# Turned blocks moved behind the other work of a slot in a fused latent-attention kernel

**Profile.** The page is one execution under the profiler, slowest core; times in us unless marked ns, Lnnn a source line. Parts: engine busy times, 40 slices in busy tenths (PEclk is TensorE's granted clock), DMA queues, the critical chain, the costliest instruction groups (busy, mean ns, idle before and its releaser), DMA issues.

```text
span 856.1 us, 12459 instructions
## 1 busy us (share of the span) xinstructions
PE 773.1 (90%) x4305; PEld 575.3 (67%) x4305; DVE 459.0 (54%) x1077; ACT 448.7 (52%) x1004; POOL 397.5 (46%) x336
## 2 busy tenths in 40 slices
PE   6938989999989898989999898999898989896866
PEld 2736676776767685858676767777676768573655
DVE  0614455555646463736464655565564637373666
ACT  1326656565646465555556555656564646462324
POOL 0027463735454545555554637364545454521360
PEclk9969999999999999999999999999999999998997
DMA  7260141212130203020212112131212120100002
GB/s 269 50 190 14 39 156 26 81 25 81 26 81 22 84 17 90 14 87 18 85 23 49 49 22 80 26 81 25 81 25 81 22 57 14 53 13 13 1 1 98
DMA packets 54830, 48.57 MB, mean 57 GB/s; under 512 B 37872, under 2 KB 38512, under 8 KB 54512
## 3 DMA queue, kind: packets, MB, share of 16 engines
q1 hardware_dynamic: 54768, 47.78, 19.7%
HBM read 35.83 MB, written 2.23 MB: 44 GB/s over the span
## 4 chain that ended last, share of the span: by engine, by line
PE 83%; DVE 5%; issue 4%; DMA 3%; ACT 3%; SPq 0%; POOL 0%; ACTq 0%; DVEq 0%
PE bank_ps L513 15%; PE bank_ps L504 14%; PE bank_ps L489 10%; PE bank_ps L493 8%; PE bank_ps L491 8%; PE bank_ps L536 4%; PE bank_ps L538 4%; PE bank_ps L537 4%; PE bank_ps L452 2%; PE bank_ps L602 2%; PE bank_ps L522 2%; PE bank_ps L465 1%; PE bank_ps L467 1%; PE bank_ps L469 1%; PE bank_ps L466 1%
## 5 line engine op out<-in xcount | busy, mean ns | idle before, releaser
L1031 DVE CUSTOM_DVE_ANT_0 bank_ps<-bank_ps,maskrow 128x128 f32<-128x128 f32 (+7 forms) x256 | 195.9, 766 | 271.4 <-PE bank_ps L493 257.2
L786 ACT ACTIVATE probs_sb<-bank_ps,low_col 128x128 f32<-128x128 f32 (+7 forms) x256 | 190.0, 742 | 131.9 <-DVE low_col L1031 127.3
L775 ACT ACTIVATE turned<-bank_ps 128x512 f32<-128x512 f32 (+1 forms) x192 | 104.4, 544 | 175.2 <-PE bank_ps L504 173.2
L504 PE MATMUL bank_ps<-id,probs_sb 128*128 128x128 f32 x1152 | 170.7, 276 | 0.2 <-ACT probs_sb L786 0.2
L489 PE MATMUL bank_ps<-key_hi,q_hi 128*128 128x512 f32 (+5 forms) x384 | 120.7, 369 | 50.3 <-issue 33.1
L504 PEld LDWEIGHTS bank_ps<-id,probs_sb 128*128 128x128 f32 x1152 | 139.3, 141 | 14.3 <-ACT probs_sb L786 0.5
L489 PEld LDWEIGHTS bank_ps<-key_hi,q_hi 128*128 128x128 f32 x384 | 71.0, 193 | 106.2 <-issue 57.4
L513 PE MATMUL bank_ps<-turned,values 128*64 128x512 f32 (+3 forms) x768 | 141.1, 496 | 0.0
L931 POOL TENSOR_TENSOR q_lo<-raw,q_hi 128x512 fp32r<-128x512 f32 x62 | 79.0, 1277 | 76.8 <-ACT q_hi L750 72.5
L493 PE MATMUL bank_ps<-key_hi,q_lo 128*128 128x512 f32 (+5 forms) x384 | 111.1, 343 | 0.0
L491 PE MATMUL bank_ps<-key_lo,q_hi 128*128 128x512 f32 (+5 forms) x384 | 111.0, 343 | 0.0
(11 more groups left out here) (152 smaller groups left out, 976.9 us busy)
## 6 DMA issues: line engine op xcount, KB each, us to landing
qw_sb<-in_qw SPq DMA_DIRECT2D x16, 576.0 KB, 6.1
ow_sb<-in_ow SPq DMA_DIRECT2D x16, 576.0 KB, 5.3
swp<-raw SPq DMA_DIRECT2D x132, 64.0 KB, 2.0
att<-inv_rows SPq DMA_DIRECT2D x64, 128.0 KB, 3.3
turned<-in_xT SPq DMA_DIRECT2D x4, 512.0 KB, 6.6
y<-in_x SPq DMA_DIRECT2D x1, 2048.0 KB, 9.5
out<-turned SPq DMA_DIRECT2D x8, 256.0 KB, 2.0
cos_sin<-in_tables SPq DMA_DIRECT2D x1, 1024.0 KB, 11.2
```

The lines of the kernel that those rows point to most:

```text
L504: mm = pe.transpose(o[:, (j - 4 * c) * P:(j - 4 * c + 1) * P], probs(unit)[:, j * P:(j + 1) * P], id32[:, :])
L775: act.activation(turned(unit, 0), o[:, 0:n * P].rearrange("p (j q) -> p j q", j=n), ACT.Copy).then_inc(act_freed, 1)
L786: act.activation(by_piece(probs(u), u), score_ps(u), ACT.Exp, scale=-1.0, bias=low_col[:, u:u + 1], accum_out=sum_col[:, column(u):column( ...
L1031: dve.tensor_tensor_reduce(out=o, in0=o, in1=by_piece(maskrow[:, S - width(u):], u), scale=-SCALE, scalar=BIG, op0=ALU.add, op1=ALU.min, a ...
```

**Starting point.**

| what | value |
|---|---|
| median of 3 runs | 855.74 us (853.62 to 856.01) |
| the profiled execution: time, span | 857.95 us, 856.1 us |
| TensorE matmul busy | 773.1 us, 90% |
| VectorE busy | 459.0 us, 54% |
| ScalarE busy | 448.7 us, 52% |
| GpSimd busy | 397.5 us, 46% |
| chain that ended last, share of TensorE | 83% |
| mean granted TensorE clock | 0.964 of full speed |

**Reference program.**

```python
# x: (1, 1024, 512); H = 32 heads, latent rank 64, rotary 64
c_q = x @ w_q_down                                   # 192 wide
q_nope = (c_q @ w_q_up_nope)                         # 32 heads x 128
q_rope = apply_rope(c_q @ w_q_up_rope)               # 32 heads x 64
c_kv = x @ w_kv_down                                 # 64 wide, shared by all heads
k_rope = apply_rope(x @ w_k_rope)                    # 64 wide, shared by all heads
q_lat = einsum('bhsd,hdr->bhsr', q_nope, wuk)
scores = (q_lat . c_kv + q_rope . k_rope) / sqrt(192)
probs = softmax(where(causal, scores, min))
out_lat = einsum('bhst,btr->bhsr', probs, c_kv)
attn = einsum('bhsr,hdr->bhsd', out_lat, wuv).reshape(b, s, H * 128) @ w_out
x = layernorm(x + attn)
# feed-forward: base matrix 512x512 plus a top-2 of 8 mixture of rank-16 adapters
x = layernorm(x + x @ W_base.T + b_base + experts(x))
```

**Change tried.** A slot's order on TensorE was scores, turned blocks, other work; it becomes scores, other work, turned blocks. The copies of the turned blocks on ScalarE and VectorE move behind exponential or mask and the other work of the slot, and the jobs take the banks of the ring in the new order.

```diff
--- before.py
+++ after.py
@@ -69,14 +69,13 @@
 def slot_jobs(g, u):
 
     pair, unit = turned_in(g, u)
-    names = [f"t{unit}_{c}" for c in range(pieces(unit))] if pair >= 0 else []
     nxt, old = g + 1 < PAIRS, g >= 1
-    names += ["a_1"] * (u == 0) + ["b_1"] * (u == 1)
+    names = ["a_1"] * (u == 0) + ["b_1"] * (u == 1)
     names += ["n"] * (u == 2 and old) + ["m"] * (u == 2 and nxt)
     names += ["a_0"] * (u == 6 and nxt) + ["b_0"] * (u == 7 and nxt)
     if old:
         names += {8: ["o_0", "o_1"], 9: ["o_2"], 10: ["o_3"], 11: ["o_4"], 13: ["o_5"], 14: ["o_6"], 15: ["o_7"]}.get(u, [])
-    return names
+    return names + ([f"t{unit}_{c}" for c in range(pieces(unit))] if pair >= 0 else [])
 
 
 def evictor(name):
@@ -636,8 +635,8 @@
             for g in range(PAIRS):
                 for u in range(UNITS):
                     score(g, u)
+                    filler(g, u)
                     turn(g, u)
-                    filler(g, u)
 
 
             turn(PAIRS, 0)
@@ -848,9 +847,9 @@
 
             for g in range(PAIRS):
                 for u in range(UNITS):
-                    put_down(g, u)
                     exponentials(g, u)
                     extra(g, u)
+                    put_down(g, u)
 
             put_down(PAIRS, 0)
             put_down(PAIRS, 1)
@@ -1119,8 +1118,8 @@
             for g in range(PAIRS):
                 for u in range(UNITS):
                     mask_unit(g, u)
+                    extra(g, u)
                     put_down(g, u)
-                    extra(g, u)
 
             put_down(PAIRS, 0)
             put_down(PAIRS, 1)
```

**Predicted.** TensorE was taken to bound the attention loop. 15 pairs x 0.45 = 6.8 us, plus 0.5 us at the end, less 2 us, gave 855.7 + 5.3 = 861.0 us, range 854.5 to 866.0.

**Effect.** The edit cost 1.5% of the run time.

The changed kernel takes 868.60 us (median of 4 runs, 867.81 to 869.71), the kernel before 855.88 us beside it: the ratio is 1.0154 (95% interval 1.013 to 1.0178), so it is 12.7 us slower. The profiled execution after took 867.83 us with a span of 866.0 us, 9.9 us over the span of before.

What follows compares the result with a forecast made beforehand.

Steps and rivals of the forecast that it cites:

- The bank wait at the border: At slot 0's turned blocks, TensorE waits for ScalarE's copy freeing slot 15's bank: about 0.25 us, estimated 0.35 us per pair.
- The wait of slot 2: In slot 2 the fused output weights wait for slot 1's query bank, copied by ScalarE until 457.57: 0.1 us more.
- The deduction of 2 us: Taken off the summed waits, as each gap is a small difference of larger numbers: 2 us.
- That nothing else moves: In the loop nothing is removed; what moves is when a bank of the ring of three comes free; no other term.
- The ends of the loop: At the end, the last turned blocks follow with no query between: 0.5 us.
- That the wait at slot 8 would stay the same: Ahead of slot 8's scores, once per pair, the wait behind mask, exponential, q_hi and q_lo stays: 33.1 us in 15 waits.
- The strongest way to the other side: Ahead of slot 8, earlier exponentials shorten the chain 0.3 us per pair, bank waits near zero: about 851 us; faster 0.10.

**Why the prediction was wrong in its size.**

The prediction said 861.0 us with a range to 866.0; measured were 868.6. The direction was right, and so was the kind of cause, a bank at the pair's border that comes free late. The sum was too small by more than half: 5.3 us forecast, 12.7 measured. The step that failed is that nothing but the bank waits moves inside the loop: half-clock stretches at slot 8 had no term and cost 3.1 us, and the first and the last pair were put at 0.5 us and cost 2.4. That the bank waits come out at 4.8 us for the loop, as the forecast's 6.8 less 2 do, is luck: the wait was placed at another job and behind another engine, and the deduction had no ground.

**The main cause.** Three banks of PSUM, the memory that TensorE writes to, are handed from job to job in a ring. With the other work ahead of the turned blocks, the first job of a pair (slot 0's query) takes the bank of the last output of the pair before. VectorE empties that bank only after the 1.23 us mask over the 1024 columns of slot 15, and TensorE waits. Slot 0 grows from 2.36 to 2.88 us and an undisturbed pair from 44.84 to 45.18; the 2.88 and the 45.18 were measured on two chips alike. Over 14 pairs that is 4.8 us, the largest single item of the 9.9 us between the two profiled executions; the half-clock stretches, read from one execution of each kernel, add 3.1. That it is the ring and not the order of matmuls in each slot was shown in two ways: with the three slots at the border (15, 0 and 1) put back and thirteen left in the new order the pair took 44.75 us; with slot 15 alone in the new order slot 0 took 3.60 us and the kernel 894.4 us, against 863.5 for the kernel before on that chip.

**The bank wait at the border** was forecast at 0.35 us per pair, and 0.52 was measured. The kind of wait was right, the place was off by one job. The prediction put the wait at the turned blocks of slot 0, behind ScalarE's copy; the timeline has it one job earlier, at the query, behind VectorE's addition. When the turned blocks follow, ScalarE's copy, which runs from 458.60 to 459.19, has just ended:

```profile
457.26 0.68 DVE L1067 TENSOR_TENSOR y<-y,bank_ps 128x512 f32<-128x512 f32 x1
458.00 0.50 PE L464 MATMUL bank_ps<-c_hi,st_hi 128*128 128x512 f32 x1 [0.19 <-DVE y L1067]
458.60 0.59 ACT L774 ACTIVATE turned<-bank_ps 128x512 f32<-128x512 f32 x1
459.33 1.06 PE L503 MATMUL bank_ps<-id,probs_sb 128*128 128x128 f32 x8
```

The idle time itself is 0.2 us. The query starts 0.35 us later behind the slot's first score than slot 1's does, and the rest of the slot takes about 0.15 us more. The prediction followed one bank of the three and did not ask the same of the job that goes first.

**The wait of slot 2**, for the bank of slot 1's query, was forecast at 0.1 us; slot 2 went from 2.48 to 2.51.

**The deduction of 2 us** for small differences of larger numbers had no ground: the wait was longer, not shorter, than the difference read, and without the deduction the forecast would have been 863.0 us.

**That nothing else moves** missed by 0.2 us per pair in the other direction: the remaining slots together got shorter, so that 0.52 at slot 0 left 0.34 per pair, 4.8 us over 14 pairs. What makes them shorter was not shown.

**The ends of the loop** were forecast at 0.5 us, and the first and the last pair cost 1.2 us each (0.5 of the last pair's is its bank wait at slot 0, which the forecast counts with the others). In the last pair, ScalarE's two 1024-wide weight copies now come between an exponential and the copy of turned blocks, and slot 11 takes 3.22 instead of 2.30 us. TensorE's timeline of the changed kernel:

```profile
765.24 0.74 PE L503 MATMUL bank_ps<-id,probs_sb 128*128 128x128 f32 x5 [0.73 <-ACT turned L774]
```

and ScalarE's, with the weight copy and the copy of turned blocks that frees the bank:

```profile
763.56 1.05 ACT L827 ACTIVATE c_lo<-base_w 128x1024 fp32r<-128x1024 f32 x1
764.51 0.58 ACT L774 ACTIVATE turned<-bank_ps 128x512 f32<-128x512 f32 x1
```

In the first pair there is no output projection to fill the slots, and the turned blocks wait for ScalarE in the same way (0.62 us in slot 11, 0.35 in slot 15).

**That the wait at slot 8 would stay the same** held for its length (4.47 and 4.56 us from slot 7's scores to slot 8's) and failed for what follows from it. Behind that wait TensorE is granted 1.2 instead of 2.4 GHz for a stretch (a half-clock stretch) in some pairs, at 1.55 us each. In the profiled execution before it was five of the pairs 1 to 14, in the changed one seven, 3.1 us that the sum had no term for. The windows of the changed kernel around one of them, that of pair 8, where the wait is 3.2 us (window; length; busy time of TensorE, its weight loads, VectorE, ScalarE and GpSimd; granted clock as the third number from the end):

```profile
412.00:431.00 19.00, 18.35 (x107) 11.47 (x104) 8.35 (x24) 10.55 (x32) 9.78 (x9) 1.00 0.35 98
431.00:436.80 5.80, 3.21 (x10) 2.95 (x11) 0.89 (x2) 1.24 (x3) 2.48 (x2) 0.71 0.11 28
436.80:455.00 18.20, 18.20 (x111) 14.57 (x110) 12.55 (x25) 10.17 (x21) 11.50 (x9) 1.00 0.09 15
```

The pairs that are hit went with the length of a pair in these traces: at 44.84 us every fourth (2, 6, 10, 14) and pair 1, at 45.18 every second or so, and with slot 15 alone in the new order, at about 46.03, thirteen in a row. No run changed the length alone, and on the third chip nine of fourteen pairs were hit both in the changed kernel and in that with the three slots put back, whose undisturbed pair is 0.4 us shorter. So that the length decides it is not shown. The Trainium skill, "TensorE: Matmul & The Clock Gate", section "HAM oscillation — how this bites in real kernels", describes a loop whose wait in each step makes the next step begin at the lower clock; the thirteen pairs in a row agree with it, and the twelve pairs in which the wait was taken away, by rounding slot 7's query earlier, had no such stretch. The other pairs of the kernel before, where the same wait of 2.1 us is followed by 2.4 GHz, do not agree with a rule for each step.

**A late transfer.** In one pair of the changed execution the first query's turned rows reached GpSimd about 6 us later than in the others, and slot 8 came 1.1 us late with them. The transfer was issued at its usual place and took 9.68 us to land, where the median of its kind is 2.0. From the chain that ended last, and from GpSimd's timeline:

```profile
413.21 9.68 DMA swp<-raw
```

```profile
423.03 1.27 POOL L919 TENSOR_TENSOR swp<-swp,cos_sin 64x512 f32<-64x512 f32 x1 [6.00 <-DMA swp<-raw]
```

No reason in the change was found for it. Such a landing, of over 9 us, also came once each in two variants of the changed kernel on the second chip, and in none of the three traces with the old order in nearly all slots; with one execution each that shows no cause.

**The strongest way to the other side**, that earlier exponentials shorten the chain ahead of slot 8, did not come about: slot 7 went from 4.47 to 4.56 us.

What stays open: the items as measured (bank waits 4.8, half-clock stretches 3.1, the late transfer 1.1, the ends 2.4, an earlier first score -1.3) sum to the 9.9 us, within 0.2, between the two profiled executions. The medians lie 12.7 us apart, since the profiled execution of before was 2.1 us above its median and that of after 0.8 below. For those 2.8 us there is no trace. On a third chip, where the granted clock is the same for both kernels (0.953) and in the changed kernel the transfer, not ScalarE, often sets slot 8, the same change costs 0.5% and not 1.5%. With slot 7's rounding moved ahead in both kernels, on the second chip, it costs nothing that can be measured (850.7 against 855.8 us). So the bank waits at the border and the ends are the change's own, about 5 and 2.4 us where nothing hides them, and the rest depends on how clock and transfers fall.

**What to carry to other kernels.**

When jobs change places in a ring of PSUM banks, write out for each job which one held its bank before and behind what its copy stands in the copying engine's queue, the first job after the longest slot above all; a wait taken from one job can be handed to the next (with slot 15 put back, slot 0 shrank by 0.6 us and slot 1 grew by 0.31). A wait that TensorE has in each step of a loop is not a constant: how often the lower clock follows it differed between kernels whose wait was the same, five times in fourteen pairs before and seven after. And a wait with two chains behind it, here ScalarE's rounding and a transfer with GpSimd's rotary part, gives back only the distance to the second: moving slot 7's rounding ahead was estimated at 36 us and gave 7.6.

**What the runs showed of the hardware.**

In both kernels TensorE fell to 1.2 GHz behind some waits of 2.1 us, and behind others of the same length it did not; a fall cost about 1.55 us. The same kernel took 855.9, 863.5 and 879.1 us on three chips; slots without a transfer in their chain agreed to about 0.01 us, while GpSimd started on the second query's turned rows between 13.1 and 15.5 us after the pair's first score on the first chip (the pair with the late transfer left out) and between 14.6 and 17.5 us on the third, both in the changed kernel. A transfer of 64 KB that mostly landed after 2.0 us took 9.68 us once.
